# Setup transfers split and reordered, and the steps of three engines written as flat lists in a new order

### Which function is being tuned?

```python
def _layer(x, style, w, b, mw, mb, typ):
    s = style @ mw.T + mb
    weight = SCALE * w * s[:, None, :, None]
    demod = lax.rsqrt(jnp.sum(weight * weight, axis=(2, 3)) + EPS)
    weight = weight * demod[:, :, None, None]
    ...
for i, typ in enumerate(('same', 'upsample', 'same', 'downsample')):
    out = _layer(out, style, weights[i], biases[i], mod_w[i], mod_b[i], typ)
...
logits = x_flat @ gate_w.T + expert_bias
one_hot = jax.nn.one_hot(jnp.argmax(logits, axis=-1), E)
base_out = jnp.einsum('bth,oh->bto', x, W_up)
z = jnp.einsum('nh,erh->ner', x_flat, lora_A)
d = jnp.einsum('ner,ehr->neh', z, lora_B) * SCALE
return x_in + base_out + jnp.einsum('neh,ne->nh', d, one_hot)
```

### What was edited?

- The packed transfer `setup` (682 KB) becomes `mods` (274 KB), `conv_in` and the first two tables; `tables` becomes the next two tables, `conv_edge` (without its zero padding) and three more tables; the first pair's x comes as two halves. Each part has its own semaphore, and the order is: mods, H tables, x half 0, conv_in, x half 1, Q tables, edge, V tables.
- The loops over pairs on ScalarE, VectorE and TensorE are replaced by flat lists of steps. Steps of pairs 1, 2 and 3 are interleaved with each other and with the setup in another order, and the third weight region of a pair is often multiplied ahead of the second.
- `make_q(1)` waits for the first of the two reads of the shared bank `qrB` instead of for both.
- The arithmetic of the steps, their shapes and their number are the same.

```diff
-            sp.dma_start(mod[:], setup).then_inc(l_setup, 16)
-            load_x(0)
-            sp.dma_start(tabs[:], tables).then_inc(l_tables, 16)
+            sp.dma_start(mod[:], mods).then_inc(l_mod, 16)
+            sp.dma_start(h_tab32, conv_tabs[:, 0:2, :].rearrange("p t o -> p (t o)")).then_inc(l_h_tab, 16)
+            sp.dma_start(x_cols(0, 0), x_pairs[0, :, 0, :]).then_inc(x0_landed[0], 16)
+            sp.dma_start(wT[:], conv_in).then_inc(l_conv_in, 16)
+            sp.dma_start(x_cols(0, 1), x_pairs[0, :, 1, :]).then_inc(x0_landed[1], 16)
+            sp.dma_start(q_tab32, conv_tabs[:, 2:4, :].rearrange("p t o -> p (t o)")).then_inc(l_q_tab, 16)
+            sp.dma_start(edge_in[:], conv_edge).then_inc(l_edge, 16)
+            sp.dma_start(v_tab[:], conv_tabs[:, 4:7, :]).then_inc(l_v_tab, 16)
...
@@ scalar: the flat list, up to the second pair's splits @@
+            first_h_table(0)
+            first_h_table(1)
+            h_table_hi()
+            square_w()
+            seed_v3()
+            copy_sums()
+            seed_v1()
+            root()
+            fill_t_table()
+            q_table_hi()
+            fill_r_table(0)
+            first_t()
+            fill_r_table(1)
+            scale_t(1, 0)
+            first_q()
+            seed_v1n()
+            r_table_hi()
...
@@ vector: a stretch of the flat list @@
+            first_q()
+            q_table_lo()
             r_odd_from_psum(0, 0)
+            edge_u()
+            r_table_lo()
+            scale_t(1, 1)
+            ffn_lo(0, 0)
+            edge_v()
+            h_table_lo()
+            edge_y()
+            q_split(1, 0)
+            q_split(1, 1)
             r_odd_from_psum(0, 1)
...
@@ tensor @@
-                pe.wait_ge(r_even, 2 * i)
-                pe.wait_ge(r_odd, 2 * i)
+                pe.wait_ge(r_even, 2 * i if i > 1 else upto(0, 0))
+                pe.wait_ge(r_odd, 2 * i if i > 1 else upto(0, 0))
...
+            modulate()
             keep_busy(2)
+            first_h(0)
             demod()
-            first_h(0)
+            first_h(1)
             edge_h()
-            first_h(1)
             first_q(0)
             first_q(1)
...
             first_y(0, 0)
             edge_v()
+            make_q(1)
+            edge_y()
             first_y(0, 1)
-            edge_y()
+            make_r(1)
+            turn_y(0, 0)
             first_y(1, 0)
-            turn_y(0, 0)
             first_y(1, 1)
             conv_h(1, 0)
-            make_q(1)
+            turn_y(0, 1)
             conv_h(1, 1)
-            turn_y(0, 1)
-            for i in range(1, PAIRS):
-                j = i - 1
-                if j:
-                    make_q(i)
-                    conv_h(i, 0)
-                    conv_h(i, 1)
-                ffn(j, 0, 0, FP).then_inc(z_psum, 1)
-                make_r(i)
-                ffn(j, 1, 0, FP)
-                conv_y(i, 0)
-                ffn(j, 2, 0, FP // 3)
-                turn_y(i, 0)
-                conv_y(i, 1)
-                turn_z(j)
-                ffn(j, 2, FP // 3, FP // 2 + 2)
-                turn_y(i, 1)
...
+            make_q(2)
+            ffn(0, 0, 0, 6)
+            ffn(0, 0, 6, 12)
+            ffn(0, 2, 0, 6)
+            ffn(0, 2, 6, 8)
+            ffn(0, 2, 8, 12)
+            ffn(0, 2, 12, 14)
+            ffn(0, 2, 14, 16)
+            ffn(0, 2, 16, 18)
+            ffn(0, 0, 12, 18)
+            ffn(0, 1, 0, 6)
+            ffn(0, 0, 18, 24)
+            make_r(2)
+            conv_y(1, 0)
+            ffn(0, 1, 6, 12)
+            turn_y(1, 0)
+            ffn(0, 1, 12, 18)
+            ffn(0, 1, 18, 24)
+            turn_z(0)
+            conv_h(2, 0)
+            low_rank(0, 0)
+            low_rank(0, 1)
+            conv_y(1, 1)
...
```

More of the change, by code:

```diff
@@ L188, in adaln_ffn_kernel @@
         heP, ueP, veP, yeP = tB[:, 0:EDGES * 5 * B], tB[:, 0:EDGES * 4 * B], tB[:, 0:3 * 3 * B], tB[:, 0:3 * B]
-        l_setup, l_tables, l_lora = sem("l_setup"), sem("l_tables"), sem("l_lora")
+        l_mod, l_conv_in, l_h_tab, l_q_tab, l_edge, l_v_tab, l_lora = (
+            sem(n) for n in ("l_mod", "l_conv_in", "l_h_tab", "l_q_tab", "l_edge", "l_v_tab", "l_lora"))
+        x0_landed = [sem(f"x0_landed{a}") for a in range(2)]
         l_ffn = [sem(f"l_ffn{n}") for n in range(6)]
@@ L388, in h_from_psum @@
                 act.wait_ge(h_psum, upto(i, a))
+                if i == 0 and a == 0:
+                    act.wait_ge(pool_zeros, 2)
+                    act.wait_ge(scales_ready, 1)
                 if i == 1:
@@ L396, in h_columns @@
             def h_columns(i, a):
+                if i == 0 and a == 0:
+                    act.wait_ge(h_col_ready, 1)
                 act.wait_ge(h_out, upto(i, a))
@@ L445, in yt_out @@
             def yt_out(i, a):
+                if i == 0 and a == 0:
+                    act.wait_ge(q_tab_lo, 1)
                 act.wait_ge(yt_psum, upto(i, a))
@@ L488, in _, with lora_hi, square_w @@
[L488 to L491, removed]
+            def lora_hi():
+                act.wait_ge(l_lora, 16)
+                nc.scalar.activation(BT[:], lb_raw, ACT.Copy).then_inc(bt_hi, 1)
+            def square_w():
+                act.wait_ge(l_conv_in, 16)
+                by_layer = wT[C:P].rearrange("p (l k) c -> p l (k c)", k=K)
+                nc.scalar.activation(w_sq[C:P].rearrange("p (l k) c -> p l (k c)", k=K), by_layer[:, 0::2, :],
+                                     ACT.Square).then_inc(w_sq_ready, 1)
@@ new lines, in first_h_table, with copy_sums, seed_v3 @@
+            def first_h_table(a):
+                act.wait_ge(s0_ready, 1)
+                act.wait_ge(l_h_tab, 16)
+                nc.scalar.activation(h_tab0[:, a, :, :].rearrange("p t o -> p (t o)"), h_tab32, ACT.Copy,
+                                     scale=col(s0, 0, a)).then_inc(h_tab0_ready, 1)
+            def copy_sums():
+                act.wait_ge(w2_sums, 1)
+                nc.scalar.activation(w2_sum[:, :, 1, :], w2_sum[:, :, 0, :], ACT.Copy).then_inc(w2_ready, 1)
+            def seed_v3():
+                act.wait_ge(l_conv_in, 16)
+                seed(V3R[:], w3, P, BLUR[0]).then_inc(v3_seed, 1)
@@ new lines, in seed_v1, with seed_v1n, root, fill_t_table @@
+            def seed_v1():
+                act.wait_ge(l_conv_in, 16)
+                seed(V1T[:], w1, P, 2 * BLUR[0]).then_inc(v1_seed, 1)
+            def seed_v1n():
+                act.wait_ge(l_edge, 16)
+                seed(V1n[:], w_edge[:, 2 * K:3 * K, :], C, 2 * BLUR[0]).then_inc(v1n_seed, 1)
+            def root():
+                act.wait_ge(var_ready, 1)
+                nc.scalar.activation(rt_tmp[:], var[:], ACT.Sqrt).then_inc(root_ready, 1)
+            def fill_t_table():
+                act.wait_ge(v3_ready, 1)
+                nc.scalar.activation(t_const[0:C, :, :], V3R[0:C, 0::2, :], ACT.Copy)
+                nc.scalar.activation(t_const[C:P, :, :], V3R[C:P, 1::2, :], ACT.Copy).then_inc(act_tables, 1)
@@ new lines, in first_t, with first_q, fill_y_table @@
+            def first_t():
+                act.wait_ge(act_tables, 1)
+                act.wait_ge(e3_ready, 1)
+                nc.scalar.activation(T0[:, 0, :], t_const[:], ACT.Copy, scale=col(E3, 0, 0)).then_inc(t0_ready[0], 1)
+            def first_q():
+                act.wait_ge(scales_ready, 1)
+                act.wait_ge(q0_psum, 1)
+                nc.scalar.activation(Q0[:, 0, :], qr_cols(0, 0), ACT.Copy, scale=col(E2, 0, 0)).then_inc(q0_ready[0], 1)
+            def fill_y_table():
+                act.wait_ge(pool_zeros, 2)
+                act.wait_ge(v3_ready, 1)
+                for e in range(2):
+                    r = slice(C * e, C * e + C)
+                    nc.scalar.activation(y_tab[r, 1:4, 0:C], V3R[r, 1 - e::2, :], ACT.Copy)
+                    ins = nc.scalar.activation(y_tab[r, 0:3, C:P], V3R[r, 1 - e::2, :], ACT.Copy)
+                ins.then_inc(etab_ready, 1)
@@ L494, in _ @@
-            nc.scalar.activation(Q0[:, 0, :], qr_cols(0, 0), ACT.Copy, scale=col(E2, 0, 0)).then_inc(q0_ready[0], 1)
-            act.wait_ge(h_col_ready, 1)
+            r_from_psum(0, 0)
             h_columns(0, 0)
             h_from_psum(0, 1)
+            ffn_hi(0, 0)
             h_columns(0, 1)
[L499 to L503, removed]
@@ L520, in _ @@
-            nc.scalar.activation(stat[:, HI, R_TAB:TABLES, :], r_tab32[:], ACT.Copy).then_inc(r_tab_hi, 1)
-            ffn_hi(1, 0)
+            r_from_psum(1, 1)
+            scale_t(2, 1)
             yt_out(0, 1)
-            for i in range(1, PAIRS):
[L524 to L555, removed]
@@ L556, in _ @@
-            z_out(PAIRS - 1)
+            ffn_hi(2, 0)
+            h_from_psum(1, 0)
+            ffn_hi(2, 1)
+            h_columns(1, 0)
+            r_split(1, 0)
+            q_split(2, 0)
+            h_from_psum(1, 1)
+            h_columns(1, 1)
+            q_split(2, 1)
+            scale_t(3, 0)
+            h_split(1, 0)
```

(268 more changed lines are left out.)

287 lines of the change are left out of this document (91 added, 196 removed).

### Where does the old version spend its time?

One profiled execution on the slowest core, in us unless ns is written; L12 is line 12 of the kernel. 1 busy time (PEld: TensorE's weight loads), 2 busy tenths in 40 slices (PEclk: granted clock), 3 DMA queues, 4 the chain that ended last, 5 costly groups with the idle time before them and its releaser, 6 DMA issues.

```text
span 126.5 us, 1927 instructions; the slowest of 8 cores (123.3 to 126.5 us)
## 1 busy us (share of the span) xinstructions
PE 112.1 (89%) x707; PEld 105.9 (84%) x707; DVE 75.8 (60%) x180; ACT 62.0 (49%) x112; POOL 4.9 (4%) x26
## 2 busy tenths in 40 slices
PE   5288999799995996766799999999999999999990
PEld 5187778689894995756799998999999899999990
DVE  3046442526986897999964568978363875534021
ACT  4025914892499589944416557461573724200000
POOL 5001000000500000000000000000000000000000
DMA  3899898100076406200007100000620000036003
GB/s 69 230 292 276 321 360 301 43 5 0 0 243 143 156 5 239 93 0 0 0 25 240 73 0 0 0 0 5 245 87 0 0 3 5 0 133 198 5 35 131
DMA packets 3145, 12.52 MB, mean 99 GB/s; under 512 B 352, under 2 KB 480, under 8 KB 3136
## 3 DMA queue, kind: packets, MB, share of 16 engines
q1 hardware_dynamic: 3136, 12.40, 30.5%
HBM read 10.30 MB, written 2.10 MB: 98 GB/s over the span
## 4 chain that ended last, share of the span: by engine, by line
PE 67%; DVE 13%; ACT 11%; DMA 5%; issue 2%; ACTq 0%
PE f2B L1039 12%; PE f1B L1039 10%; PE f0B L1039 8%; DMA mod<-setup 5%; DVE WT L646 5%; PE yB L1012 5%; ACT WT L459 4%; PE yB L957 3%; PE h1B L929 3%; PE h0B L929 3%; PE qrB L998 3%; PE h0B L973 2%; PE h1B L973 2%; PE tB L1025 2%; PE qrB L986 2%
## 5 line engine op out<-in xcount | busy, mean ns | idle before, releaser
L1039 PE MATMUL f2B<-WT,YT 128*128 128x384 f32 x96 | 19.6, 343 | 0.0
L1039 PE MATMUL f1B<-WT,YT 128*128 128x384 f32 x96 | 17.3, 336 | 0.0
L1039 PEld LDWEIGHTS f1B<-WT,YT 128*128 128x128 f32 x96 | 16.5, 188 | 0.0
L1039 PEld LDWEIGHTS f2B<-WT,YT 128*128 128x128 f32 x96 | 16.4, 189 | 0.1
L1039 PE MATMUL f0B<-WT,YT 128*128 128x292 f32 x96 | 13.6, 298 | 1.4 <-DVE YT L641 1.4
L1039 PEld LDWEIGHTS f0B<-WT,YT 128*128 128x128 f32 x96 | 13.0, 188 | 1.7 <-DVE YT L641 1.7
L449 ACT ACTIVATE YT<-tB 128x512 fp32r<-128x512 f32 x8 | 4.8, 597 | 10.2 <-PE tB L1025 8.4
L1012 PE MATMUL yB<-G,RR 128*128 128x256 f32 x72 | 9.6, 282 | 0.0
L1012 PEld LDWEIGHTS yB<-G,RR 128*128 128x128 f32 x72 | 9.0, 189 | 0.0
L454 ACT ACTIVATE zT<-tB 96x128 fp32r<-96x128 f32 x4 | 1.1, 273 | 13.3 <-PE tB L1045 13.3
L646 DVE TENSOR_TENSOR WT<-stage,WT 128x584 fp32r<-128x584 f32 (+1 forms) x8 | 6.6, 855 | 0.4 <-ACT WT L459 0.4
(11 more groups left out here) (170 smaller groups left out, 208.8 us busy)
## 6 DMA issues: line engine op xcount, KB each, us to landing
X<-x_pairs SPq DMA_DIRECT2D x4, 513.0 KB, 6.6
rows<-x SPq DMA_DIRECT2D x4, 512.0 KB, 4.5
rows<-ffn_w SPq DMA_DIRECT2D x2, 768.0 KB, 15.0
stage<-ffn_w SPq DMA_DIRECT2D x2, 768.0 KB, 10.7
out<-rows SPq DMA_DIRECT2D x3, 512.0 KB, 2.9
stage<-ffn_w SPq DMA_DIRECT2D x2, 584.0 KB, 11.5
mod<-setup SPq DMA_DIRECT2D x1, 682.0 KB, 6.0
tabs<-tables SPq DMA_DIRECT2D x1, 656.0 KB, 9.5
```

What stands on the lines that cost most here:

```text
L1039: mm = pe.matmul(fB[r][:, 0:n], YT[:, j % 2, w, c, :], WT[:, m, c, n0:n0 + n], start=(k == 0), stop=(k == FP - 1))
```

### How fast was the old version?

| | |
|---|---|
| time, median of 3 runs | 127.77 us (127.43 to 128.31) |
| profiled execution: its time, its span | 128.25 us, 126.5 us (slowest core; cores 123.3 to 126.5) |
| granted TensorE clock of the cores | 0.986 to 1.0 |
| TensorE busy | 112.1 us, 89% of the span |
| VectorE busy | 75.8 us, 60% |
| ScalarE busy | 62.0 us, 49% |
| DMA in the first five slices of 3.16 us | 69, 230, 292, 276, 321 GB/s |
| chain that ended last | TensorE 67%, VectorE 13%, ScalarE 11%, DMA 5% |
| first products (warm-up, x10, clock of the trace) | from 1.52 us, 2.50 us long |
| last product ends, last output row added | 123.5 us, 124.1 us |

### What was expected?

TensorE was taken to bound the kernel, so only idle time ahead of its dense stretch could be won: 2.7 us at the start plus 3.5 us in the ramp, 6.2 us, 127.8 to 121.6 us, range 118.8 to 125.2.

### Did it help?

New time over old: 0.9143, so faster.

The changed kernel took 117.15 us (median of 4 runs) against 128.04 us before (4 runs): 10.9 us less. The ratio is 0.9143, with a 95% interval of 0.9087 to 0.9200.

The account below looks back on a forecast made before the run.

Parts of the forecast that it names:

- both terms of the sum: TensorE's idle time at the start, 2.7 us, and in the ramp, 3.5 us; 6.2 us in all.
- the start: Modulation products wait for a 682 KB transfer; with 274 KB in front they begin 2.5 us earlier; term 2.7 us.
- the ramp: Up to 60.8 us, TensorE idles 6.0 us behind RR, YT and Y; other products fill a bit over half, 3.5 us.
- a filled wait of 0.4 us: In the setup, the first pair's H product moves ahead of the demodulation and fills a TensorE wait of 0.4 us.
- The later pairs stay dense: The later pairs' new order should leave TensorE dense, as each wait has other products ahead of it.
- The way to the slower side: Fixed lists: 2 us new waits per later pair, ramp gives nothing, about 131 us; slower by over 1%: chance 0.06.

### Why was the prediction too small?

The forecast was faster, 121.6 us with a range of 118.8 to 125.2; the time was 117.15 us. Direction and places were right; both terms of the sum were too small: 2.7 us forecast for the start against 4.4 us in the traces, and 3.5 us for the waits of the ramp, the part behind the setup in which the pairs overlap for the first time, against 6.2 us. (The first was also added up wrongly: an earlier start of 2.5 us and a filled wait of 0.4 us are 2.9 us.)

**The main cause** is that before the change VectorE bounded the stretch with pair 0's FFN, and that the change has VectorE do 5.8 us of that stretch's work in idle time ahead of it. When that FFN begins, VectorE has done 25.5 us of its work instead of 19.7 us. Four edits show its size, each run added to the one before, in medians of all runs: the kernel before 128.05 us; the split transfers and the new order of the setup up to the first edge products 124.92 us; the new setup order of VectorE and ScalarE as well 124.59 us; the products of pair 1's weights with their splits ahead of pair 0's FFN (`make_q(1)`, `make_r(1)`) 120.06 us; the interleaving of the later pairs 117.15 us. The second and the third step together, 4.9 of the 10.9 us, are this cause, the largest of three parts; the start is 3.1 us and the interleaving 2.9 us. That it is VectorE's work and not the order of TensorE's products is shown by the second step, which leaves TensorE's list as it is: with 1.8 us of VectorE's work moved ahead, the stretch takes 22.9 instead of 24.8 us on all eight cores. (1.3 us of ScalarE's work moved as well, but it is busy for only 16.4 us of the stretch, where VectorE is for 23.1 us.) The third also moves TensorE's products, and shortens the stretch to 19.2 us with 4.0 us less work of VectorE in it; for that step VectorE's share is argued from these lengths. In the times the second step shows only 0.3 us, because in each of its runs a core with a mean clock of 0.983 or 0.984 was the slowest; the median core of the profiled executions has 122.6 us with the start alone, 120.4 us after the second step and 117.5 us after the third.

- **The start, forecast 2.7 us, was mis-sized by 1.7 us.** The modulation products begin 2.9 us earlier, where 2.5 us were forecast (3.82 against 6.74 us). But `first_q(0)`, the first step behind H, begins 4.4 us earlier on the profiled slowest cores (15.16 against 19.59 us). The missing part is TensorE's own pace: `first_h(1)` (the second half of pair 0's H) takes 2.57 instead of 3.69 us and `edge_h` (its edge columns) 0.89 instead of 1.57 us, 1.8 us together, for the same products. The prediction took the durations of the products as fixed. Against that stands a wait of 0.8 us for the half of x, which it left out. With the transfers and the setup order alone the kernel gained 3.1 us in the median.
- **The ramp, forecast 3.5 of 6.0 us, was mis-sized by 2.7 us.** This is the larger miss of the two: "VectorE is nearly full there ... and only its earlier idle time can take the surplus. I count a bit over half." The mechanism was right and the size was a guess. Behind the start of `first_q(0)`, waits of 0.6 us in the setup and 6.1 us in the ramp became one of 0.6 us. The trace of the kernel before held the number: VectorE was busy for 19.7 of the first 40.0 us, so there were 20 us of idle time to take 6 us of work. What had to be asked was whether the operands of that work can be there so early. They can: pair 1's weight products need only the scales and tables of the setup.
- **What fills TensorE.** The interleaving of the later pairs is worth 2.9 us (120.06 against 117.15 us with the old loops). With pair 2's weight and H products put back behind pair 0's FFN the kernel took 123.44 us, 6.3 us more, part of it from new waits further on (1.2 and 1.3 us), so as a price of these products it is too high.
- **The transfers.** With the transfers of the kernel before and all of the new order the kernel took 118.79 us. So in the medians the order alone gives 9.3 of the 10.9 us, and the split transfers 1.6 us on top.
- **The finer wait.** It wasn't run by itself. In the new lists the splits of pair 1's Q stand ahead of pair 0's second R read on both engines, so that with the coarse wait `make_q(1)` would wait for a step that waits for it. By the code it is a condition of that order and not a gain of its own.
- **The later pairs stay dense**, as forecast: TensorE is busy for 48.70 of 48.70 us from 63.5 us on. The way to the slower side, new waits on fixed lists, didn't come.

The pace of the early products was seen in two other runs. With 10 instead of 5 warm-up products in the kernel before, TensorE waits at most 0.4 us for the first transfer instead of 1.3 to 2.7 us, and `first_h(1)` takes 2.00 us on all eight cores, where it took 3.48 to 3.78 us on five of them. The DMA engines are as busy in both, so contention isn't it. But the shorter wait isn't needed: with the transfers of the kernel before and the new order, TensorE again waited 0.8 to 2.8 us for the first transfer, and `first_h(1)` took 1.98 to 2.45 us on all eight cores. So the new order of the early products brings the better pace without the smaller first transfer. That order has `first_h(0)` ahead of the demodulation and `first_h(1)` ahead of `edge_h`; which of the two does it wasn't tested. "TensorE: Matmul & The Clock Gate" in the Trainium skill says, in the section on the clock gate, that the default state is throttled and activity releases the throttle. The run with more warm-up products agrees, with 2.00 against up to 3.78 us. The same section says that one and the same kernel has more or fewer slow products from run to run. Here they differ from core to core within one execution, with 2.00 beside 3.78 us for the same eight products.

### What carries over to other kernels?

Before sizing a reordering, cut the trace at the first and last product of the stretch and set each engine's busy time beside its length: an engine that is busy for 93% of it, while TensorE waits in it, is the first to suspect of setting the length, and what it can gain is its idle time ahead of the stretch (20 us here), if the operands can be there. A test is to leave TensorE's list as it is, move that engine's work, and see whether the stretch shortens by as much (1.9 us for 1.8 us here). Pull forward the small products whose results feed the longest chains on the full engine, and see whether a wait on a shared bank forbids it only because it is coarser than it needs to be. Don't take the durations of early products from the trace before as fixed when the change alters what TensorE does ahead of them.

### What did the runs show of the hardware?

A wait of TensorE of 1.8 us was followed by a lower clock on some cores and not on others, and what that cost depends on who bounds the stretch. On core 1 of the kernel before, the wait for RR ends at 48.14 us, and the granted clock is 0.57 in the next 4 us, near the lower of the two levels (1.2 GHz, 0.5):

```profile
46.00:48.00 2.00, 0.30 (x2) 0.00 (x0) 1.30 (x3) 1.97 (x4) 0.00 (x0) 1.00 0.44 172
48.00:52.00 4.00, 3.86 (x19) 3.86 (x20) 4.00 (x7) 4.00 (x6) 0.00 (x0) 0.57 0.00 0
52.00:54.00 2.00, 2.00 (x16) 1.97 (x15) 1.93 (x5) 0.20 (x2) 0.04 (x1) 1.00 0.00 0
```

Its six and twelve products take 1.60 and 2.52 us, where core 6, with the same wait and its clock at 1.00, takes 0.99 and 1.59 us. Yet core 1 loses nothing by it: its wait of 1.1 us for Y is gone, and the stretch with pair 0's FFN takes 24.75 us on both cores. TensorE is busy for 1.3 us more in it, and VectorE for the same 23.1 us (core 1, then core 6):

```profile
36.85:61.60 24.75, 21.35 (x136) 20.77 (x137) 23.05 (x40) 16.37 (x25) 0.38 (x2) 0.93 0.19 65
40.02:64.77 24.75, 20.06 (x136) 19.20 (x137) 23.06 (x40) 16.36 (x25) 0.38 (x2) 1.00 0.22 78
```

The eight cores' spans differ by 3.2 us because pair 0's FFN begins between 36.85 us (core 1) and 40.02 us (core 6). In the run with the new start and the new setup order of VectorE and ScalarE, a wait of 1.76 us was followed by a clock of 0.55 for 3.5 us on core 0 and not on the other seven. There it did cost 1.5 us, the third `first_y` taking 3.51 instead of 1.97 us. In the profiled execution of the changed kernel the longest wait after the warm-up is 0.9 us, no core's mean clock is under 0.995, and the cores lie within 1.2 us of each other.

At the very start the granted clock of the rows doesn't show the lower level: from 16.1 to 19.6 us it reads 1.00 on core 6 of the kernel before, while the eight products of `first_h(1)` take 3.69 us, against 2.00 us on core 0. There the durations of equal products are what tells the level.
